# A gated scan and a binary feed-forward layer: the gates of token group 2 in full precision products

## The diff under test

The set of groups whose gates are made by parts shrinks from {2, 3} to {3}. Group 2's gate is made by project_gate from u and W_dt as they are; its two u_high on ScalarE and two u_low on VectorE are gone. VectorE makes wdt_low behind gate_out(1), where it stood behind drive(0, 0); TensorE waits for both halves of W_dt ahead of group 3's gate.

```diff
--- before.py
+++ after.py
@@ -65,7 +65,7 @@
     by_scalar = {(0, 0), (1, 0), (2, 1)}
     by_scalar1 = {0, 1, 2}
     squares_by_scalar = {2}
-    split_gate = {2, 3}
+    split_gate = {3}
 
     WARM = 16
 
@@ -439,8 +439,6 @@
             lambdas(0, 1)
             silus("u", 1, 1)
             silus("u", 2, 0, 1)
-            u_high(2, 0)
-            u_high(2, 1)
             gates(1, 0)
             lambdas(1, 0)
             gates(1, 1)
@@ -660,12 +658,12 @@
             pe.wait_ge(wout_in, 16)
             project_out(0)
             project_in("u", 3, 0)
+            project_gate(2, 0)
+            project_in("u", 3, 1)
+            project_gate(2, 1)
+            project_out(1)
             pe.wait_ge(wdthi_ready, 1)
             pe.wait_ge(wdtlo_ready, 1)
-            project_gate_by_parts(2, 0)
-            project_in("u", 3, 1)
-            project_gate_by_parts(2, 1)
-            project_out(1)
             project_gate_by_parts(3, 0)
             turn_x1(0)
             project_in("z", 2, 1)
@@ -905,21 +903,19 @@
             lambdas(0, 0)
             norm_weight_low(2)
             drive(0, 0)
-            wdt_low()
             dve.wait_ge(lam_zeroed, 1)
             scan(0, 0)
             drive(0, 1)
             scan(0, 1)
-            u_low(2, 0)
             gate_out(0)
             drive(1, 0)
-            u_low(2, 1)
             scan(1, 0)
             drive(1, 1)
             norm_weight_low(3)
             scan(1, 1)
             residual1(0)
             gate_out(1)
+            wdt_low()
             u_low(3, 0)
             drive(2, 0)
             u_low(3, 1)
```

## The computation

```python
h = x * rsqrt(mean(x * x, -1) + EPS) * w_norm
u, z = split(einsum('bkd,ed->bke', h, W_in))      # 256 features each
u = silu(u)
lam = sigmoid(einsum('bki,ji->bkj', u, W_dt) + b_dt)   # the gate
s[t] = lam[t] * s[t-1] + (1 - lam[t]) * u[t]           # along each sequence
y = einsum('bki,di->bkd', s * silu(z), W_out)
x1 = layernorm(x + (x + y))
...
# second layer: weights binarised to mean(|w|) * sign(w)
x2 = layernorm(x1 + gelu(x1 @ bw1.T + b1) @ bw2.T + b2)
```

## The kernel as it stood

| what | value |
|---|---|
| time, median of 2 runs | 71.41 us (71.0 to 71.82) |
| the profiled execution's own time | 71.4 us |
| its span in the profile | 69.6 us |
| PE busy | 62.1 us (89%) |
| DVE busy | 55.9 us (80%) |
| ACT busy | 49.8 us (72%) |
| POOL busy | 18.8 us (27%) |
| granted TensorE clock, mean | 0.999 of full speed |
| PE's share of the chain that ended last | 63% |

### One profiled run, no edit

The page is one execution under the profiler, slowest core; times in us unless marked ns, Lnnn a source line. Parts: engine busy times, 40 slices in busy tenths (PEclk is TensorE's granted clock), DMA queues, the critical chain, the costliest instruction groups (busy, mean ns, idle before and its releaser), DMA issues.

```text
span 69.6 us, 1216 instructions
## 1 busy us (share of the span) xinstructions
PE 62.1 (89%) x376; PEld 51.6 (74%) x376; DVE 55.9 (80%) x169; ACT 49.8 (72%) x99; POOL 18.8 (27%) x29
## 2 busy tenths in 40 slices
PE   1997896999999999999999999997999999999600
PEld 1985663558646898897886998995989998899500
DVE  0258787999999999999999799999897619927860
ACT  5135739999897998979999996957759731993100
POOL 5080677000000000750150000560505200734630
PEclk9999999999999999999999999999999999999999
DMA  0879992000000000000000000000000040003714
GB/s 0 208 222 309 329 341 62 0 0 0 0 5 0 0 9 0 0 0 5 0 0 0 0 0 0 9 0 0 0 0 0 24 127 0 9 0 90 216 33 118
DMA packets 6358, 3.68 MB, mean 53 GB/s; under 512 B 720, under 2 KB 5968, under 8 KB 6352
## 3 DMA queue, kind: packets, MB, share of 16 engines
q1 hardware_dynamic: 6352, 3.61, 17.9%
HBM read 2.56 MB, written 1.05 MB: 52 GB/s over the span
## 4 chain that ended last, share of the span: by engine, by line
PE 63%; DMA 7%; DVE 7%; SPq 5%; POOL 5%; ACT 4%; issue 3%; POOLq 1%; DVEq 0%
PE rows L620 13%; PE wide L572 10%; PE rows L586 8%; DMA bdt_sb<-in_b_dt 7%; PE wide L523 4%; PE wide L529 4%; PE wide L524 4%; PE wide L610 3%; PE wide L608 3%; PE turn L599 3%; PE wide L561 3%; PE wide L560 3%; PE wide L564 3%; POOL rstd L294 2%; SPq L238 2%
## 5 line engine op out<-in xcount | busy, mean ns | idle before, releaser
L620 PEld LDWEIGHTS rows<-bw2T,hid 128*128 128x128 f32 x128 | 14.9, 192 | 0.3
L620 PE MATMUL rows<-bw2T,hid 128*128 128x128 f32 x128 | 15.0, 275 | 0.0
L294 POOL TENSOR_TENSOR rstd<-vare,minus_half 128x4 f32<-128x4 f32 x4 | 5.8, 1458 | 30.8 <-DVE vare L808 30.8
L341 ACT ACTIVATE hid<-wide,b_sb,alpha 128x512 f32<-128x512 f32 x16 | 11.6, 778 | 3.4 <-PE wide L610 3.3
L783 DVE TENSOR_TENSOR_SCAN s<-lam,s 128x512 f32<-128x512 f32 x8 | 9.7, 1217 | 0.0
L303 POOL TENSOR_TENSOR rstd<-vare,minus_half 128x2 f32<-128x2 f32 (+2 forms) x7 | 5.4, 786 | 11.1 <-DVE vare L845 11.1
L572 PE MATMUL wide<-u,wdt_sb 128*128 128x512 f32 x16 | 7.4, 597 | 0.8 <-ACT u L341 0.8
L523 PE MATMUL wide<-hT_hi,win_lo 128*128 128x512 f32 (+1 forms) x20 | 7.9, 407 | 0.2 <-DVE win_lo L710 0.2
L586 PEld LDWEIGHTS rows<-wout_sb,gated 128*128 128x128 f32 x64 | 7.7, 192 | 0.3
L586 PE MATMUL rows<-wout_sb,gated 128*128 128x128 f32 x64 | 7.8, 275 | 0.0
L608 PE MATMUL wide<-x1T_hi,sign 128*128 128x512 f32 x16 | 6.7, 420 | 0.0
(11 more groups left out here) (80 smaller groups left out, 118.7 us busy)
## 6 DMA issues: line engine op xcount, KB each, us to landing
x_sb<-in_x SPq DMA_DIRECT2D x3, 256.0 KB, 4.0
w_sb<-in_w SPq DMA_DIRECT2D x2, 256.0 KB, 5.2
out_y<-y SPq DMA_DIRECT2D x2, 256.0 KB, 2.3
out_y<-y SPq DMA_DIRECT2D x4, 128.0 KB, 1.8
x_sb<-in_x SPq DMA_DIRECT2D x2, 128.0 KB, 2.2
win_sb<-in_W_inT SPq DMA_DIRECT2D x1, 256.0 KB, 2.8
wdt_sb<-in_W_dtT SPq DMA_DIRECT2D x1, 256.0 KB, 5.0
w1T_sb<-in_w1T SPq DMA_DIRECT2D x1, 256.0 KB, 5.2
```

Source lines behind the costliest of these rows:

```text
L294: nc.gpsimd.tensor_tensor(rstd1[:, g], vare1[:, g], minus_half[:], ALU.pow).then_inc(rstd1_ready, 1)
L341: nc.scalar.activation(dst, wide[i % BANKS][:], func, **more).then_inc(chunk_taken, 1)
L620: last = nc.tensor.matmul(rows[n % ROW_BANKS][:, j - a], hid[:, g % 2, c, j * P:(j + 1) * P], bw2T[:, c], start=(c == 0), stop=(c == HC - 1))
```

## A guess before measuring

The prediction took TensorE to bound the kernel where the change acts: 71.4 us plus 0.67 us for group 2's two gate chunks gave 72.05 us, with relief elsewhere counted as beside the path. It forecast 72.0 us, range 71.4 to 72.7 us.

## Measured

The changed kernel took 71.66 us (median of 43 runs, 71.01 to 72.63) against 71.26 us (42 runs, 70.92 to 72.31). Runs that were disturbed as a whole are left out of the ratios.

The account below looks back on a forecast made before the run.

Parts of the forecast that it names:

- a chunk costs 1.715 us in full precision and 1.38 us by parts: Group 2's gate on TensorE: full precision products for two chunks instead of by parts add 0.67 us.
- the chain of waits is one unbroken line of its products: From 11.1 to 38 us TensorE's products alone were said to form the chain, so TensorE bounds the kernel there.
- 71.4 + 0.67: Whole kernel: 71.4 us for before plus 0.67 us more for TensorE at group 2's gate, or 72.05 us.
- nothing behind gives time back: Behind the chain that ends the 0.4 us wait at 48 us, the rest is TensorE again, so no time returns.
- the copies taken from ScalarE and VectorE would bring at most 0.1 us: Relief between 16 and 23 us: at most 0.1 us passes norm_weight_low(3) at 24.43 us, which needs group 3's hT_hi.
- wdt_low was to delay VectorE by 0.6 us: Behind gate_out(1), wdt_low delays VectorE 0.6 us, about TensorE's own lateness; u_low(3,1) still precedes its product, so no new wait.
- The rival named in the prediction: Relieved of 2.9 us, VectorE and ScalarE shorten the chain between 40 and 48 us, giving 71.4 us; no separate chance given.

## Review

### Why the prediction was right on the cost and wrong on the size

The main cause: the full precision gates cost TensorE 0.68 us more, but TensorE's line alone did not set the time of the kernel before. Up to x1 of group 1 the path over VectorE, GpSimd and ScalarE came later than TensorE, and the longer gates first used up that lead. Measured: 0.33 us more for the change (0.21 to 0.44 us); the kernel before with 0.93 us of TensorE's products taken out at the same place gained only 0.18 us (-0.04 to 0.40 us), and with 1.40 us put in lost 1.05 us (0.73 to 1.37 us).

The traces show 0.17 us of lead, at the tanh of group 3's gate: ScalarE began it 0.27 us behind TensorE's product before, being busy, and 0.10 us behind it after, having waited for it. Two more traces agree: from the first gate to the last row the kernel takes 0.52 us more for 0.68 us of work with the gates alone changed, and 1.21 us more for the 1.40 us put in. The rest of the missing 0.35 us, some 0.15 to 0.2 us, is not pinned down: in the profiled execution the first gate started 0.12 us earlier, and all of the change but the gates' time measured -0.12 us (-0.34 to 0.09 us).

- That a chunk costs 1.715 us in full precision and 1.38 us by parts, 0.67 us for two, was right: 1.72 us in the changed kernel, 0.68 us. In the Trainium skill, the page "FP8 and Floating Point Precision", section "TensorE Precision Notes", counts four passes for a true FP32 product; the trace agrees roughly, with 0.86 us (3.43 us for four) against 0.23 us for one fp32r product of the same shape.
- The step that failed is "the chain of waits is one unbroken line of its products", with the sum 71.4 + 0.67 and "nothing behind gives time back". The chain names one engine for each moment, the one that came last; it doesn't tell by how much. TensorE's waits showed nothing at 33 and 38 us because a wait under the records of earlier products is not counted: the four transposes of x1 of group 0 took 0.56 us before and 0.44 us after, 0.12 us of hidden wait, and those of group 1 take 0.66 us in both kernels, since they wait for VectorE's half of x1 (it ended at 38.11 us before, 0.06 us ahead of them). The path to that x1 led through ScalarE's busy list before and through TensorE's longer gates only after. So 0.67 us should have been counted less TensorE's lead; the whole change measured 0.33 us.
- That the copies taken from ScalarE and VectorE would bring at most 0.1 us was not refuted: all of the change but the gates' time gave -0.12 us (-0.34 to 0.09 us). The gates alone, with nothing spared, cost 0.49 us (0.24 to 0.75 us). Together that is 0.37 us, about what the whole change cost, but the intervals are too wide to fix the share of each.
- wdt_low was to delay VectorE by 0.6 us. It did so by less: u_low(3, 0) started at 29.81 us after and 29.39 us before, 0.42 us later, and x1 of group 1 0.36 us later (37.90 against 37.54). That was rightly held to lie beside TensorE's own delay: VectorE's low half of x1 of group 0, which stands between the two on its list, started 0.03 us behind the end of ScalarE's high half (34.96 against 34.34 + 0.59 = 34.93), so it was held by ScalarE, behind the late tanh, and not by wdt_low.
- The rival named in the prediction, that relieved engines shorten the chain between 40 and 48 us, did not come: from the transposes of x1 of group 1 to those of group 2 there are 10.10 us after (48.64 - 38.54) and 10.11 us before.
- The prediction also started from 71.4 us, the two runs of before that were known, where more runs gave 71.26 us.

That another path limited the kernel before is shown a second way: with only ScalarE's order around x1 of group 0 changed in the kernel before, and no product touched, it gained 0.36 us (0.14 to 0.59 us). The same order on the changed kernel cost time (0.59 us over before, where the change itself costs 0.33), by a late start of one tanh that stays unexplained.

### What to carry to other kernels

A row of waits without an entry doesn't mean that an engine has no slack: look at every point where two engines' lines meet, and compare when each arrives and how long the step takes elsewhere. Here two full lists met within 0.1 to 0.3 us: work added to one cost its length less the slack, and work taken from one bought next to nothing. The cheapest test is a dose: products taken out and put in at the same place, with all else as it was.

### What the runs showed of the hardware

The load of b_dt, which the first gate waits for, landed 4.43 to 5.31 us after its issue in profiles of seven kernels in which the loads are the same (b_dt's piece of the chain), and the first gate's start spread from 10.50 to 11.37 us with it (10.50 us at 4.43, 11.37 us at 5.31). The end of a single profile can therefore move by as much as the change costs; the verdicts above rest on the medians of many runs, and the profiles only show where the time lies. A tanh of ScalarE that had waited started 0.39 us behind the product that released it in one kernel and 0.10 us behind it in the changed one; what makes the difference was not found.
